# A decoder kernel's attention rebuilt: split query and key rows through DRAM, scores made by query and by key

## The chip, the cores and the metric

One core of a Trainium2 chip runs the whole kernel as one program. The metric is the device time in microseconds (us), from a profile or from a timed execution. TensorE multiplies, VectorE, ScalarE and GpSimd (POOL) do the elementwise work, SyncE (SP) issues DMAs in order of its queue.

## The reference

16 sequences of 128 tokens, width 256, 16 heads of 16. Six sublayers, each followed by a layer norm without weights:

```python
x = ln(x + attention0(x))            # stage 0 CAUSAL: biases, causal mask
x = ln(x + experts0(x, ctx, itok))   # dense experts
x = ln(x + ffn(x))                   # stage 1 SCALED: per-head sigmoid factor on q, gated output,
                                     # then top-2 routing into 8 experts
x = ln(x + attention2(x))            # stage 2 ROTARY: rotary q and k (the band covers all 128 keys)
x = ln(x + attention3(x, ctx))       # stage 3 CROSS: k and v from the context (width 128), biases
x = ln(x + experts1(x))              # 6 of 8 experts and a shared one

def attention(q, k, v):
    return softmax(q @ k.T / 4 + mask) @ v      # per sequence and head, then the output projection
```

## The kernel before

`attention(stage, prefetch)` is built four times. Each time 16 blocks (one sequence, 128 queries on the partitions) go through a pipeline of four roles in one step: `p` projects block s, `a` scores block s-1, `c` finishes block s-2, `l` does output projection and layer norm of block s-3. Every engine has its own queue, written by hand for one step (`step(p, a, c, l)`), and a hardware loop (`attention_steps`) runs four steps a pass; waits are on counting semaphores. There are 19 steps in a stage.

The 16 heads are four groups of four (HG). Products of scores use float32 values in two parts, high and low, in the type fp32r. Per block: QK and V projections (L477, L492); on ScalarE, VectorE and GpSimd the parts `kparts`, `qhigh`, `qlow` (L592, L593, L675, L747), interleaved by head in 32 columns each; twelve TensorE transposes of them (through the helper's L423); block-diagonal keys `kdiag` written from PSUM (L414); per group two products of 512 columns (L522, L523), whose scores have queries on the partitions; row maxima on VectorE (L707); 16 exponentials on ScalarE, which take the maximum as a bias (L549); 16 transposes of the probabilities to keys (L423), copied by VectorE (L703); 16 products with `v` (L538), whose ones column gives the denominator; four transposes back (`oT`, L423), reciprocal and `att` (L690, L695), two transposes, the output product (L509), residual and statistics (L714 to L723), the root on GpSimd (L752), normalise (L733). In stage 0 a mask product stands ahead of each group (L521). Stage 1 has two output products, with a gate between.

SyncE loads x four blocks ahead, issues the prefetch of later weights (in stage 0 constants, a first expert's weights and the contexts; in stage 1 `wa` and `wb`, 4 MB each; in stage 3 three of 1.25 MB) after the first four loads, and then alternates load and store. In stage 1 GpSimd begins with filling `routed` in DRAM (5.9 MB) and with splitting `bias`, before its first `xb`.

Of the kernel before, what the change touches and what calls it, by code (L numbers as in the profile page):

```python
# [58 lines left out]
class At:  # L59


    def __init__(self, stage, b, half, quarter):
        self.b, self.n, self.half, self.p, self.q = b, b + NB * stage, half, quarter % 2, quarter


def at(stage, b):
    return At(stage, b, b // 2, b % 4) if 0 <= b < NB else None


# [5 lines left out]


def attention_steps(eng, stage, step):


    for b in range(3):  # L80
        step(*(at(stage, b - back) for back in range(4)))
    with eng.Fori(0, (NB - 4) // 4) as j:
        for u in range(3, 7):
            step(*(At(stage, j * 4 + (u - back), j * 2 + (u - back) // 2, (u - back) % 4) for back in range(4)))
    for b in range(NB - 1, NB + 3):
        step(*(at(stage, b - back) for back in range(4)))


def program(nc, t, out):
    ctx = ExitStack()  # L90
    with ctx:
# [15 lines left out]
        routed = dram("routed_dram", [SLOTS * P, ROW])  # L107
        bias_parts = dram("bias_parts_dram", [E, 2, HID + D])
# [7 lines left out]
        QKB, VB, OTB, TB = bank[0], bank[1], bank[2], bank[3]  # L116
        SB = [bank[4], bank[5]]
        PTB = [bank[6], bank[7]]
# [4 lines left out]
        maskq = sb("maskq", [P, HG, P], BF16)  # L123
# [4 lines left out]
        v = [sb(f"v_{i}", [P, H, HP]) for i in range(2)]  # L128
# [31 lines left out]
        qkv_made = sem("qkv_made")  # L160
        qkT_made = sem("qkT_made")
        s_made = sem("s_made")
        probsT_made = sem("probsT_made")
        av_made = sem("av_made")
        o_made = sem("o_made")
        attT_made = sem("attT_made")
        proj_made = sem("proj_made")
        xT_kept = sem("xT_kept")
        probs_kept = sem("probs_kept")
        high_kept = sem("high_kept")  # L170
        qT_kept = sem("qT_kept")
        kT_kept = [sem(f"kT_kept_{i}") for i in range(2)]
        oT_kept = sem("oT_kept")
        attT_kept = sem("attT_kept")
        qk_kept = sem("qk_kept")
        klow_kept = sem("klow_kept")
        qlow_kept = sem("qlow_kept")
        v_kept = sem("v_kept")
        max_kept = sem("max_kept")
        probsT_kept = sem("probsT_kept")  # L180
        rden_done = sem("rden_done")
        att_kept = sem("att_kept")
        res_done = sem("res_done")
        ln_step = sem("ln_step")
        ln_done = sem("ln_done")
        xb_done = sem("xb_done")
        rstd_done = sem("rstd_done")
        kdiag_cleared = sem("kdiag_cleared")
        passed = sem("passed")

# [47 lines left out]
        row_loaded = sem("row_loaded")  # L238
        row_meta = sem("row_meta")
# [47 lines left out]
        maskf = start.enter_context(nc.sbuf_tensor("maskf", [P, P], F32))  # L287
        consts = [(ident[:], t["ident"]), (maskf[:], t["maskq"]), (wqkv[:, CAUSAL], t["wqkv"][:, CAUSAL]), (wo[:, CAUSAL], t["wo"][:, CAUSAL])]
# [11 lines left out]
        with nc.Block() as block:  # L300
# [8 lines left out]
            @block.vector  # L309
            def _(dve):  # L310

                dve.wait_ge(loaded, LOADED)
                dve.tensor_copy(identb[:], ident[:])
                dve.tensor_copy(maskq[:], maskf[:].unsqueeze(1).broadcast_to([P, HG, P]))

            @block.gpsimd
            def _(pool):
# [3 lines left out]
                for i in range(2):  # L321
                    pool.memset(v[i][:], 0.0).then_inc(init, 1)
                pool.wait_ge(init, 5)
                for i in range(2):
                    pool.memset(v[i][:, :, DK:DK + 1], 1.0).then_inc(init, 1)
                pool.wait_ge(init, 7)
# [7 lines left out]

        def attention(stage, prefetch):
# [5 lines left out]

            x = [sb(f"x_{i}", [P, D]) for i in range(2)]
            cx = [sb(f"cx_{i}", [P, P]) for i in range(2)]
            xb = [sb(f"xb_{i}", [P, D]) for i in range(4)]
            xT = sb("xT", [P, KT + 1, P])

            qk = sb("qk", [P, 2, H, DK])
            kparts, qhigh, qlow = (sb(n, [P, H, 2, DK], F32R) for n in ("kparts", "qhigh", "qlow"))  # L350
            qhT, qlT = (sb(n, [P, NG, P], F32R) for n in ("qhT", "qlT"))
            kdiag = sb("kdiag", [P, NG, HG, P], F32R)
            negmax = sb("negmax", [P, NG, HG])
            probs = [sb(f"probs_{g}", [P, HG, P]) for g in range(NG)]
            probsT = [sb(f"probsT_{i}", [P, HG, P]) for i in range(2)]
# [4 lines left out]
            y = sb("y", [P, D])  # L360
# [7 lines left out]
            lin = sb("lin", [P, H])  # L368
            tanh_q = sb("tanh_q", [P, H])
            fac = sb("fac", [P, H])  # L370
            gz = sb("gz", [P, D])
            gth = sb("gth", [P, D])
            gated = sb("gated", [P, D])
            fill = sb("fill", [P, ROW])
            bias, biash, biasl = (sb(n, [E, HID + D], dt) for n, dt in (("bias", F32), ("biash", F32R), ("biasl", F32R)))
            TL, TR = TB[:, 0:D], TB[:, D:2 * D]

            def attention_sp(sp, stage):
                src, dst = X_IN[stage], X_OUT[stage]

                def load(a):

                    wait(sp, xT_made, a.n - 1)
                    wait(sp, xb_done, a.n - 1)
                    sp.dma_start(x[a.p][:], src[bass.ds(a.b, 1)].rearrange("a p n -> (a p) n")).then_inc(x_loaded[a.p], 16)
                    if stage == CROSS:
                        sp.dma_start(cx[a.p][:], t["ctx"][bass.ds(a.b, 1)].rearrange("a p n -> (a p) n")).then_inc(x_loaded[a.p], 16)

                def store(a):
                    sp.wait_ge(ln_done, a.n + 1)  # L390
                    sp.dma_start(dst[bass.ds(a.b, 1)].rearrange("a p n -> (a p) n"), xo[a.p][:]).then_inc(x_stored[a.p], 16)

                for b in range(4):
                    load(at(stage, b))
                for to, what in prefetch:
                    sp.dma_start(to, what).then_inc(big_loaded, 16)
                with sp.Fori(0, (NB - 4) // 2) as j:
                    for u in range(2):
                        load(At(stage, j * 2 + (4 + u), j + 2, u))
                        store(At(stage, j * 2 + u, j, u))  # L400
                for b in range(NB - 4, NB):
                    store(at(stage, b))
                prefetched[0] += 16 * len(prefetch)
                wait(sp, big_loaded, prefetched[0])
                for i in range(2):
                    sp.wait_ge(x_stored[i], 16 * (NB // 2) * (stage + 1) + 16)

            def x_count(a, stage):

                return (a.half + 1) * (32 if stage == CROSS else 16) + 16 * (NB // 2) * stage  # L410

            def keep_kT(copy, r):
                rows = slice(HP * r, HP * (r + 1))
                return copy(kdiag[rows, :, r, :], QKB[rows, :].rearrange("p (g k) -> p g k", g=NG))  # L414

            def stored(l):

                return l.half * 16 + 16 * (NB // 2) * stage + 16

            def attention_pe(pe, stage):  # L420
# [5 lines left out]
                def step(p, a, c, l):  # L426
                    if a:

                        def heads(q):
                            return lambda g: q[:, HG * g:HG * (g + 1)].bitcast(F32).rearrange("p h a d -> p (h a d)")  # L430

                        pe.wait_ge(klow_kept, a.n + 1)
                        transposes(QKB, heads(kparts), NG, qkT_made)
                        pe.wait_ge(v_kept, a.n + 1)
                        pe.wait_ge(high_kept, 2 * a.n + 2)
                        transposes(VB, heads(qhigh), NG, qkT_made)
                    if l:
                        pe.wait_ge(att_kept, l.n + 1)
                        transposes(TL, lambda k: att[:, k * P:(k + 1) * P], KT, attT_made)
                    if a:  # L440
                        pe.wait_ge(qlow_kept, a.n + 1)
                        wait(pe, oT_kept, a.n - 1)
                        transposes(OTB, heads(qlow), NG, qkT_made)
                    if c:
                        probs_to_keys(c, 0)
                        probs_to_keys(c, 1)
                    if l and stage != SCALED:
                        product(l, wo[:, stage], proj_made)
                    if l and stage == SCALED:
                        product(l, gatew, gate_made)  # L450
                    if p:
# [3 lines left out]
                        if stage == CROSS:  # L455
                            pe.transpose(VB[:, KT * P:(KT + 1) * P], cx[p.p][:], ident[:])
# [1349 lines left out]
```

## Time and profile before

| | us |
|---|---|
| median of 3 runs | 1725.94 (1720.92 to 1726.95) |
| the profiled execution | 1720.96 |
| its span | 1719.1 |
| PE / DVE / ACT / POOL busy | 1495.5 / 1192.0 / 786.6 / 420.0 |
| mean granted TensorE clock | 0.941 |

Busy times are unions of an engine's instructions over the span. A TensorE record's length includes pipeline latency that the next one overlaps, so pieces are read from start to start. The clock is a share of 2.4 GHz.

### The profile page before, as it was taken

The page shows a single profiled execution, that of the slowest core. Times are in us where ns is not written, and L with a number is a line of the kernel's source. Part 1 is how long each engine was busy: PE and PEld are TensorE (multiplying, and loading weights), DVE is VectorE, ACT ScalarE, POOL GpSimd, SP SyncE. Part 2 cuts the span into 40 slices and gives each one's busy share as a digit, 9 for nine tenths or more (in the row PEclk, how much of TensorE's full clock was granted, in tenths as well). Part 3 has the DMA queues.
Part 4 walks back from the last instruction along what each step waited for, and adds up shares of the span by engine and source line. Part 5 has one row for each costly group of instructions (what it writes and reads, how often), then busy time and mean ns, then how long its engine had stood idle before and what let it go on. Part 6 is the DMA issues. An engine that isn't in the chain of part 4 may idle for free. (4 is left out here: it accounts for less than half of the span.)

```text
span 1719.1 us, 32058 instructions
## 1 busy us (share of the span) xinstructions
PE 1495.5 (87%) x9738; PEld 1121.9 (65%) x9761; DVE 1192.0 (69%) x2551; ACT 786.6 (46%) x2075; POOL 420.0 (24%) x522
## 2 busy tenths in 40 slices
PE   6999979999999849999745888599997999779997
PEld 4666669998899726666542444366664677468886
DVE  4888854555454728888622777599995999757777
ACT  4676621222222127777412433477764777523332
POOL 2121131111020022232214777222111222160000
PEclk9999989999999969999857999799997999879999
DMA  5200030001000163000033221000003001010000
GB/s 171 87 23 20 16 105 25 25 12 37 12 25 0 37 256 124 19 18 18 13 134 101 57 61 44 16 20 18 24 16 122 24 31 31 18 35 1 26 13 25
DMA packets 52524, 79.97 MB, mean 47 GB/s; under 512 B 9044, under 2 KB 41813, under 8 KB 51676
## 3 DMA queue, kind: packets, MB, share of 16 engines
q1 hardware_dynamic: 48476, 66.51, 11.8%
q0 software_dynamic: 3968, 12.48, 1.9%
q8 instruction: 40, 0.66, 0.2%
q14 instruction: 40, 0.33, 0.1%
HBM read 53.93 MB, written 25.95 MB: 46 GB/s over the span
## 5 line engine op out<-in xcount | busy, mean ns | idle before, releaser
L549 ACT ACTIVATE probs<-bank,negmax 128x128 f32<-128x128 f32 x1024 | 288.3, 385 | 81.1 <-DVE negmax L707 74.9
L747 POOL TENSOR_TENSOR qlow<-qk,qhigh 128x512 fp32r<-128x512 f32 x64 | 85.1, 1330 | 531.9 <-ACT qhigh L593 531.9
L943 ACT ACTIVATE hid_high<-bank 128x512 fp32r<-128x512 f32 x128 | 76.5, 598 | 273.9 <-PE bank L897 273.9
L707 DVE TENSOR_REDUCE negmax<-bank 128x4 f32<-128x512 f32 x256 | 171.9, 685 | 33.5 <-PE bank L523 32.2
L973 DVE SCALAR_TENSOR_TENSOR hid_low<-bank,hid_high 128x512 fp32r<-128x512 f32 x128 | 87.5, 689 | 141.1 <-ACT hid_high L943 138.8
L703 DVE COPY probsT<-bank 128x512 f32<-128x512 f32 x256 | 169.4, 684 | 14.5 <-PE bank L423 12.7
L423 PE MATMUL bank<-ident,probs 128*128 128x128 f32 x1024 | 150.3, 280 | 0.0
L911 PE MATMUL bank<-wb_high,hid_high 128*128 128x256 f32 x512 | 144.3, 282 | 0.0
L913 PE MATMUL bank<-wb_high,hid_low 128*128 128x256 f32 x512 | 144.2, 282 | 0.0
L912 PE MATMUL bank<-wb_low,hid_high 128*128 128x256 f32 x512 | 144.1, 281 | 0.0
L522 PE MATMUL bank<-kdiag,qhT 128*128 128x512 f32 x256 | 131.5, 514 | 3.0 <-ACT probs L549 2.4
L423 PEld LDWEIGHTS bank<-ident,probs 128*128 128x128 f32 x1024 | 111.5, 141 | 25.4 <-issue 21.0
L538 PE MATMUL bank<-probsT,v 128*32 128x128 f32 x2048 | 99.4, 283 | 3.2 <-DVE probsT L703 1.2
L538 PEld LDWEIGHTS bank<-probsT,v 128*32 128x32 f32 x2048 | 43.1, 108 | 90.0 <-issue 63.6
L523 PE MATMUL bank<-kdiag,qlT 128*128 128x512 f32 x256 | 101.5, 397 | 0.0
L895 PE MATMUL bank<-xT_high,wa_high 128*128 128x512 f32 x256 | 101.2, 395 | 0.0
L896 PE MATMUL bank<-xT_low,wa_high 128*128 128x512 f32 x256 | 101.0, 395 | 0.0
L897 PE MATMUL bank<-xT_high,wa_low 128*128 128x512 f32 x256 | 101.0, 395 | 0.0
L477 PE MATMUL bank<-wqkv,xT 128*128 128x512 f32 x192 | 96.5, 627 | 2.8 <-ACT xT L573 2.8
L912 PEld LDWEIGHTS bank<-wb_low,hid_high 128*128 128x128 f32 x512 | 96.5, 188 | 1.3
L911 PEld LDWEIGHTS bank<-wb_high,hid_high 128*128 128x128 f32 x512 | 96.4, 188 | 1.3
L913 PEld LDWEIGHTS bank<-wb_high,hid_low 128*128 128x128 f32 x512 | 96.4, 188 | 0.0
(266 smaller groups left out, 3433.3 us busy)
## 6 DMA issues: line engine op xcount, KB each, us to landing
x_dram<-xo SPq DMA_DIRECT2D x48, 128.0 KB, 1.7
x<-x_dram SPq DMA_DIRECT2D x48, 128.0 KB, 2.0
routed_dram<-fill POOLq DMA_DIRECT2D x1, 5934.0 KB, 19.0
t_row<-routed_dram SPq DMA_DIRECT2D x23, 258.0 KB
w_raw<-in_wa SPq DMA_DIRECT2D x8, 512.0 KB, 3.5
w_raw<-in_wb SPq DMA_DIRECT2D x8, 512.0 KB, 3.5
wa<-in_wa SPq DMA_DIRECT2D x1, 4096.0 KB, 12.2
wb<-in_wb SPq DMA_DIRECT2D x1, 4096.0 KB, 23.3
```

The source lines that it names most:

```text
L423: ins = pe.transpose(dst[:, k * P:(k + 1) * P], src_of(k), ident[:])
L522: pe.matmul(s[:], qhT[:, g, :], kdiag[:, g], start=stage != CAUSAL, stop=False)
L523: pe.matmul(s[:], qlT[:, g, :], kdiag[:, g], start=False, stop=True).then_inc(s_made, 1)
L538: ins = pe.matmul(OTB[HP * r:HP * (r + 1), g * P:(g + 1) * P], v[c.p][:, HG * g + r, :], probsT[g % 2][:, r, :], start=True, stop=True, sk ...
L549: ins = act.activation(probs[g][:, r, :], SB[g % 2][:, r * P:(r + 1) * P], ACT.Exp, bias=negmax[:, g, r:r + 1])
L703: dve.tensor_copy(probsT[g % 2][:].rearrange("p r q -> p (r q)"), PTB[g % 2][:]).then_inc(probsT_kept, 1)
L707: dve.tensor_reduce(negmax[:, g, :], SB[g % 2][:].rearrange("p (r k) -> p r k", r=HG), AX.X, ALU.max, negate=True).then_inc(max_kept, 1)
L895: pe.matmul(z[:], wah[u][:, k, w], xTh[:, k, cols(g)], start=k == 0, stop=False)
L896: pe.matmul(z[:], wah[u][:, k, w], xTl[:, k, cols(g)], start=False, stop=False)
L911: pe.matmul(o, hidh[i % 2][:, c, w], wbh[u][:, c, :], start=c == 0, stop=False)
L912: pe.matmul(o, hidh[i % 2][:, c, w], wbl[u][:, c, :], start=False, stop=False)
L913: ins = pe.matmul(o, hidl[i % 2][:, c, w], wbh[u][:, c, :], start=False, stop=c == HC - 1)
```

## The change

The loop is unrolled in Python: 21 steps a stage, with six roles: `p` (block s), `h` (s-1), `a` (s-2), `c` (s-3), `l` (s-4), `m` (s-5). The order of the queues in a step is new. What is done to a block:

- p: transposes of x, QK and V projections; the q and k rows are left unsplit in `raw` (in stage 2 GpSimd makes them, in stage 1 q is scaled and k copied).
- h: four transposes of `raw` give rows by (head, dim) in PSUM; ScalarE copies the high part, VectorE subtracts the low one. SyncE puts both to a DRAM buffer `parts` in five DMAs, and fetches them back in eight: 48 rows (16 dims x three parts) for each half of the partitions, plain for one operand and on a block diagonal of two heads for the other, once with q plain (`qpl`, `kdi`), once with k plain (`kpl`, `qdi`).
- a: scores by query, two products of 256 columns a group; four row maxima; their transpose; high and low part of it (`mTh`, `mTl`), which SyncE puts in four DMAs as rows 48 and 49 (112, 113) of `qdi`, where `kpl` has ones.
- c: scores by key with the maximum subtracted by those rows; four exponentials of 512 columns straight to `pT`; products with v as before.
- l, m: as before, with normalise in the step after.

ScalarE issues the prefetch, two DMAs a step from step 3. Filling and bias splitting run on GpSimd in step 8 of stage 0. `wb` is loaded in `routing`, which waits for it. VectorE clears four tensors of 128x2048 at the start of a stage, GpSimd four of 128x1024.

```diff
+                def pair_products(to, g, plain, diag, mask, inc):
+                    beta, up = g // 2, g % 2
+                    for v_ in range(2):
+                        q = 2 * up + v_
+                        n = slice(beta * P, (beta + 1) * P)
+                        o = to[:, v_ * D:(v_ + 1) * D]
+                        if stage == CAUSAL:
+                            pe.matmul(o, identb[:], mask[:, 0:2, :], start=True, stop=False)
+                        ins = pe.matmul(o, plain[:, q, n], diag[:, :, q, n], start=stage != CAUSAL, stop=True)
+                    ins.then_inc(inc, 1)
...
+            def attention_sp(sp):
...
+                    if a1:
+                        put_parts(a1)
+                    if s >= 1 and at(s + 1):
+                        load(at(s + 1))
+                    if a2:
+                        forms(a2, st_made, kpl, qdi, 1, t_form)
+                    if a1:
+                        forms(a1, s_made, qpl, kdi, 0, s_form)
+                    if a2:
+                        put_max(a2)
+                    if a5:
+                        store(a5)
...
+                def forms(a, made, plain, diag, which, done):
+
+                    i = a.p
+                    sp.wait_ge(parts_out[i], 80 * (a.u + 1))
+                    if a.b >= 2:
+                        sp.wait_ge(made, 4 * a.n - 4)
+                    for j in range(2):
+                        rows = slice(64 * j, 64 * j + 48)
+                        sp.dma_start(plain[i][rows].bitcast(F32), part_rows(i, which, j)).then_inc(done[i], 16)
+                        sp.dma_start(diag[i][rows, j].bitcast(F32), part_rows(i, 1 - which, j)).then_inc(done[i], 16)
...
+                def put_max(a):
+
+                    i = a.p
+                    sp.wait_ge(mTh_kept, a.n + 1)
+                    sp.wait_ge(mTl_kept, a.n + 1)
+                    for j in range(2):
+                        for k, m in enumerate((mTh, mTl)):
+                            row = 64 * j + 48 + k
+                            sp.dma_start(qdi[i][row:row + 1, j].rearrange("a q (b n) -> a (q b) n", b=2).bitcast(F32),
+                                         m[i][8 * j:8 * j + 8].bitcast(F32)).then_inc(m_put[i], 16)
...
-            attention(SCALED, [(wa[:], t["wa1"]), (wb[:], t["wb1"])])
-            routing(posu, meta, se)
+            attention(SCALED, [(wa[:, k], t["wa1"][:, k]) for k in range(KT)])
+            wb = scope.enter_context(nc.sbuf_tensor("wb", [P, E, HC, D], F32))
+            routing(posu, meta, se, wb)
```

TensorE's queue for one step is now (waits in brackets): raw transposes (h); oT transposes (l); x transposes (p); scores 0, 1 (a) [forms of a]; att transposes (l) [att]; scores by key 0, 1 (c) [forms and maxima of c]; output product (l) [attT]; scores 2 (a); values 0 (c); scores 3 (a); QK projection (p); scores by key 2, values 1, scores by key 3 (c); in stage 1 gated transposes (l); V projection (p); maxima transposed (a); values 2 (c); in stage 1 the second output product (l); values 3 (c). ScalarE's: high part (h), xT (p), exponential 0 (c), attT (l), exponentials 1 to 3 (c), in stages 1 and 2 the V copy, `mTh` (a), oT (c), prefetch. VectorE's: normalise (m), low part (h), reciprocal and att (l), maxima 0, 1, 2 (a), residual (l), maximum 3, projected rows (p), statistics (l), V bias in stages 0 and 3, `mTl` (a); in stage 1 residual and statistics come after `mTl`.

## Rows read from the trace of the kernel before

**Rows 1.** Busy time by stretch: attention stages 0 to 3 whole, then steady stage 1.
```profile
core 0: us, PE busy (x) PEld busy (x) DVE busy (x) ACT busy (x) POOL busy (x), PEclk, DMA share, GB/s
9.00:222.00 213.00, 200.12 (x1450) 134.33 (x1472) 172.00 (x321) 138.24 (x401) 42.62 (x48) 0.99 0.18 57
605.00:860.00 255.00, 210.95 (x1504) 144.62 (x1504) 191.82 (x401) 155.50 (x464) 70.38 (x88) 0.92 0.20 74
1084.00:1300.00 216.00, 197.31 (x1408) 126.64 (x1408) 183.35 (x353) 141.00 (x417) 42.60 (x48) 0.96 0.06 19
1300.00:1501.00 201.00, 181.22 (x1424) 130.64 (x1424) 171.65 (x321) 137.99 (x400) 42.65 (x48) 0.95 0.14 47
671.00:819.00 148.00, 138.47 (x1038) 97.73 (x1037) 131.26 (x277) 107.23 (x323) 44.34 (x56) 1.00 0.06 20
```

**Rows 2.** Address moves ahead of each block's store, stages 0 to 3 (first, last start).
```profile
L391 SPq MOVE x_dram<-xo x11: 29/29/29, 65.9 to 187.6; - x11
...
L391 SPq MOVE xr_dram<-xo x12: 29/29/29, 671.0 to 818.5; - x12
...
L391 SPq MOVE x_dram<-xo x12: 29/29/29, 1131.5 to 1264.5; - x12
...
L391 SPq MOVE x_dram<-xo x12: 29/29/29, 1341.9 to 1466.5; - x12
```

**Rows 3.** TensorE's timeline, one step of stage 2: start, length (us).
```profile
1155.45 1.04 PE L423 MATMUL bank<-ident,probs 128*128 128x128 f32 x8
1156.33 1.03 PE L509 MATMUL bank<-wo,attT 128*128 128x256 f32 x4
1157.19 0.38 PE L423 MATMUL bank<-ident,x 128*128 128x128 f32 x2
...
1159.56 1.88 PE L477 MATMUL bank<-wqkv,xT 128*128 128x512 f32 x4
1161.37 0.43 PE L538 MATMUL bank<-probsT,v 128*32 128x128 f32 x8
1161.73 0.66 PE L423 MATMUL bank<-ident,probs 128*128 128x128 f32 x4
1162.14 0.48 PE L522 MATMUL bank<-kdiag,qhT 128*128 128x512 f32 x1
...
1162.69 1.02 PE L492 MATMUL bank<-wqkv,xT 128*128 128x256 f32 x4
1163.64 0.99 PE L538 MATMUL bank<-probsT,v 128*32 128x128 f32 x16
```

**Rows 4.** TensorE's timeline in the expert stage: 256-column products back to back.
```profile
302.32 0.28 PE L912 MATMUL bank<-wb_low,hid_high 128*128 128x256 f32 x1
302.44 0.28 PE L913 MATMUL bank<-wb_high,hid_low 128*128 128x256 f32 x1
```

**Rows 5.** Groups of instructions by line and shape: busy us, mean ns of one.
```profile
L943 ACT ACTIVATE hid_high<-bank 128x512 fp32r<-128x512 f32 x128 | 76.5, 598 | 273.9 <-PE bank L897 273.9
...
L707 DVE TENSOR_REDUCE negmax<-bank 128x4 f32<-128x512 f32 x256 | 171.9, 685 | 33.5 <-PE bank L523 32.2 <-issue 0.3
...
L695 DVE TENSOR_TENSOR att<-bank,rden 128x256 f32<-128x256 f32 x64 | 27.2, 424 | 2.2
...
L735 DVE MEMSET kdiag<- 128x2048 f32 x4 | 7.1, 1765 | 13.4 <-PEq L1221 6.1 <-PEq L839 3.9 <-PEq L782 2.7
```

**Rows 6.** DMA issues (KB, us to landing), SyncE's issue times, a stretch of 1 KB packets.
```profile
x_dram<-xo SPq DMA_DIRECT2D x48, 128.0 KB, 1.7
...
L1080 SPq DMA_DIRECT2D rows<-xr_dram x4: 401/504/1644, 861.8 to 864.5; - x4
...
870.00:874.00 4.00, 4.00 (x36) 4.00 (x36) 0.19 (x1) 1.66 (x3) 0.00 (x0) 0.93 1.09 357
```

**Rows 7.** Waits in the first part of stage 1: us in total, times, longest.
```profile
PE bank L423 <- POOL qlow L747: 15.6, 2, 15.3
```

**Rows 8.** A stretch of the routed experts, columns as in group 1.
```profile
950.00:963.00 13.00, 11.20 (x42) 6.30 (x41) 9.70 (x33) 5.26 (x14) 9.41 (x15) 1.00 0.23 65
```

More of the change, by code:

```diff
@@ L74, in wait @@
     eng.wait_ge(sem, value)
[L77 to L86, printed above, removed]
 def program(nc, t, out):
@@ L367, in attention @@
             tmpb = sb("tmpb", [P, 2 * D])
[L368 to L375, printed above, removed]
-            TL, TR = TB[:, 0:D], TB[:, D:2 * D]
-            def attention_sp(sp, stage):
+            if stage == SCALED:
+                lin, tanh_q, fac = (sb(n, [P, H]) for n in ("lin", "tanh_q", "fac"))
+                gz, gth, gated, nrm, nrg = (sb(n, [P, D]) for n in ("gz", "gth", "gated", "nrm", "nrg"))
@@ new lines, in attention, with at, part_rows @@
+            if stage == CAUSAL:
+                fill = sb("fill", [P, ROW])
+                bias, biash, biasl = (sb(n, [E, HID + D], dt) for n, dt in (("bias", F32), ("biash", F32R), ("biasl", F32R)))
+            XV, QK, SB, PT, OTB, TB = bank[0], bank[1], bank[2:4], bank[4:6], bank[6], bank[7]
+            TL, TR = TB[:, 0:D], TB[:, D:2 * D]
+            def at(b):
+                return Bt(stage, b) if 0 <= b < NB else None
+            def part_rows(i, which, j):
+                return parts[i].rearrange("(q j d) s n -> j (d s) q n", q=4, j=2)[j][:, :, which * D:(which + 1) * D]
@@ L395, in attention_sp @@
[L395 to L404, printed above, removed]
+                    sp.dma_start(dst[a.b], xo[a.p][:]).then_inc(x_stored[a.p], 16)
@@ L405, in attention_sp @@
+                for a in (at(NB - 1),):
+                    pass
                 for i in range(2):
                     sp.wait_ge(x_stored[i], 16 * (NB // 2) * (stage + 1) + 16)
[L408 to L414, printed above, removed]
@@ L424, in transposes, with product @@
                     ins.then_inc(inc, 1)
-                def step(p, a, c, l):
-                    if a:
[L429 to L436, printed above, removed]
+                def product(l, w, inc):
+                    wait(pe, res_done, l.n)
+                    for k in range(KT):
+                        ins = pe.matmul(TR, attT[:, k, :], w[:, k, :], start=k == 0, stop=k == KT - 1)
+                    ins.then_inc(inc, 1)
@@ new lines, in attention_pe @@
+                for s in range(STEPS):
+                    p, h, a, c, l = (at(s - k) for k in range(5))
+                    if h:
+                        pe.wait_ge(raw_kept, h.n + 1)
+                        transposes(QK, lambda k: raw[:, k * P:(k + 1) * P], 4, parts_made)
+                    if l:
+                        pe.wait_ge(oT_kept, l.n + 1)
+                        wait(pe, res_done, l.n)
+                        transposes(TB, lambda k: oT[:, k, :], NG, o_made)
+                    if p:
+                        pe.wait_ge(x_loaded[p.p], x_count(p))
+                        wait(pe, v_kept, p.n)
+                        if stage == CROSS:
+                            pe.transpose(XV[:, KT * P:(KT + 1) * P], cx[p.p][:], ident[:])
+                        transposes(XV, lambda k: x[p.p][:, k * P:(k + 1) * P], KT, xT_made)
+                    if a:
+                        scores(a, 0)
+                        scores(a, 1)
@@ L449, in step @@
[L449 to L460 removed]
+                    if c:
+                        scores_by_key(c, 0)
+                        scores_by_key(c, 1)
@@ L606, in attention_act @@
[L606 to L621 removed]
+                    if s >= 3:
+                        for to, what in later[:2]:
+                            act.dma_start(to, what).then_inc(big_loaded, 16)
+                        later = later[2:]
@@ L626, in step @@
                     if a:
-                        row_max(a, 0)
+                        row_max(a, 2)
+                    if l and stage != SCALED:
+                        residual(l)
                     if l and stage == SCALED:
```

650 lines of the change are left out of this document (331 added, 319 removed).

## The prediction

> **What bounds the kernel now.** Read first the busy time by stretch, for where the change acts: four attention stages of 213, 255, 216 and 201 us, 885 of 1719 us [rows 1]. In them TensorE is busy 94, 83, 91 and 90% of the time, VectorE 81, 75, 85 and 85%, ScalarE under 70%. Then the moves ahead of the stores, which give a step (one block of 128 queries): 121.7/10 = 12.17 us, 147.5/11 = 13.41, 133.0/11 = 12.09 and 124.6/11 = 11.33 [rows 2]. In the steady part TensorE fills the step: even in stage 1 it is 138 of 148 us [rows 1]. So attention is now a queue of TensorE's work, with few waits in it. Then TensorE's own timeline, for what each piece costs [rows 3].
>
> **What the change takes off TensorE.** Twelve transposes of the parts become four of the raw rows, sixteen of probabilities vanish, one of the maxima is added: 23 fewer. Eight start-to-start take 0.88 us, 0.11 each [rows 3]: -2.5 us a step. The scores now exist twice: eight groups of two 256-column products instead of four of two 512-column ones. A 512 group is 1162.14 to 1162.69, 0.55 us [rows 3]; a 256-column product follows another in 0.12 [rows 4], and the first also pays the weight load that nothing covers, so a new group is 0.24 to 0.44; I take 0.33, 8 x 0.33 = 2.6 against 2.2: +0.4. Stage 0 has a mask product of 256 columns before each of the 16; its row is not here, and I take 0.05 each, between nothing and the 0.12 of a 256-column product: +0.1 net against the masks removed, up to +1.9. TensorE's work is then about 10 us in stages 0 and 2, 10.3 in stage 1 and 9 in stage 3. If that were the step, 15 steps of four stages would return some 130 us.
>
> **Why I don't forecast that.** ScalarE loses the sixteen exponentials with a bias for four of 512 columns (0.60 each [rows 5]), VectorE four copies of 512 columns (0.69, as the reduction of that width [rows 5]), GpSimd the low part. None of these bound before. What is new is a ring that closes once a step. The product by key 0 needs row maxima through SyncE; the transpose of those maxima stands on TensorE behind the products by key and the V projection of the same step. Its length is A + B, whatever TensorE's busy time.
>
> A, from key product 0 to the maxima's transpose, stage 2. Two key groups 0.66 are hidden: the output product behind them waits for attT, which ScalarE copies only after exponential 0. 0.33 + 0.60 + 0.4 + handovers 0.3 = 1.65. Then product 0.86 (1156.33 to 1157.19), QK 1.81, V 0.95, two value groups 0.72, four score groups 1.32 [rows 3]: A = 7.3 us. Stage 3 has a K and V projection of half the depth, less 0.9: 6.4. Stage 0: masks in the groups behind the wait, 4 to 6 x 2 x 0.05 to 0.12, taken as 0.8: 8.1.
>
> B, from the transpose to the next key product 0, on two roads.
> Road one: result 0.3, ScalarE's small copy 0.25, VectorE's small subtraction 0.3 (estimates below the 0.42 of a 256-column one [rows 5]), then four DMA issues and one landing. An issue takes 0.40 to 0.50 (once 1.6), a 128 KB store lands 1.7 after issue [rows 6]; these are 4 KB and SBUF to SBUF, not shown, so 1.0 (no DRAM) to 2.2. I take 1.75: 0.1 + 3 x 0.5 + 1.75 = 3.35. B1 = 4.2, and 4.5 in stages 1 and 2, where the V copy sits before the small copy on ScalarE.
> Road two: value groups 0.7, oT copy 0.6, high copy 0.6, low part 0.69, reciprocal and att 0.8, att transposed 0.25, handovers 0.45: 4.1. TensorE has only about 2.9 us of work in this time, so over 1 us a step stands idle. In stage 0 ScalarE issues two prefetch DMAs a step between the oT copy and the high copy, 2 x 0.45: road two is 5.0 there and sets B.
>
> Steps: stage 0 8.1 + 5.0 = 13.1 (+0.9 on before); stage 2 7.3 + 4.6 = 11.9 (-0.2); stage 3 6.4 + 4.3 = 10.7 (-0.6).
> Stage 1 closes another ring: its second output product stands behind the maxima's transpose and waits for the gated copy, so it ends 1.5 us later. Then residual 0.42, statistics 0.8, GpSimd's root 0.6, normalise 0.4, low part 0.69 (VectorE's queue puts it behind normalise), reciprocal and att 0.8, transposes 0.25, handovers 0.8: 4.75. A there is 7.65 with the gated transposes. 7.65 + 1.5 + 4.75 = 13.9 (+0.5).
>
> **Ends of a stage.** Before: stage less 15 steps, 31, 54, 35 and 31 us [rows 1, 2]. After: four clears of 128x2048 at 1.77, 7.1 us [rows 5], where one ran, ahead of VectorE's first addition; maximum 0 comes some 24 us in (rotary projection 3, parts out and back 9, scores 5); the last steps, without projection, are 7 shorter; from the last maximum to the last store 16.5: 33, 36, 35, 32. Stage 1 loses its hole: TensorE waited 15.3 us for a low part that GpSimd made only after the filling of the routed rows [rows 7]; both fill and bias now run inside stage 0. What they cost there: 5.9 MB of filling and some 8 MB of prefetch share the engines with the parts. A step moves 0.79 MB out and 1.57 MB back, in 1 KB pieces, plus load and store, 2.6 MB; such pieces go at 357 GB/s [rows 6], 7.4 us of a 13 us step. The forms have 3 us of slack before scores need them, so I take +8 in stage 0, +2 and +3 for the weights of stages 1 and 3; with no slack it would be 40 in all. wb is moved into routing's wait for its own rows, nothing; unhidden 12.
>
> Sum: stage 0 33 + 15 x 13.1 + 8 = 237.5 (+24.5); stage 1 36 + 208.5 + 2 = 246.5 (-8.5); stage 2 35 + 178.5 = 213.5 (-2.5); stage 3 32 + 160.5 + 3 = 195.5 (-5.5); more constants +1. Together +9: 1719.1 becomes 1728 of span. The profiled execution took 1720.96 with 1.9 around the span, 5 below the shown median of 1725.94: 1735 as a median.
>
> **The price of a DMA, by row and page.** The 1.7 us of a 128 KB store is nearly all fixed, since 128 KB at 357 GB/s are 0.4 [rows 6]. The Trainium skill (DMA: Bandwidth & Descriptors, Anatomy of one DMA) puts the fixed part at about 2.0 us, most of it the write receipt. By it the puts would land 0.25 later, 30 x 0.25 = 8 us in stages 2 and 3, a sum of 1743. The row is shorter and decides.
>
> **Rivals.**
> *The rings have cover, faster.* The small puts land in 1.0 us, handovers are half, attT is never late. For it: VectorE and ScalarE become lightly loaded. Against: the order of the queues above. Each step 1.4 us shorter, 60 x 1.4 = 84: 1651. It decides against me from 0.4 us a step.
> *The transfers back bound the step.* The 48 rows of a form reach one half of the partitions, and its rate may be half: 1.57 MB at 178 GB/s is 8.8 us, and forms land 4.4 later. Two steps then hold one landing (6 us to the first form's issue, 8.8, landing 1.5) and 8.3 of TensorE: 24.7/2 = 12.4 in stage 2, 12.1 in stage 3, nothing in the others: +29, 1764. The Trainium skill (SBUF — State Buffer, Door 1: The DMA port swizzle) says that partitions 0 to 31 and 32 to 63 share ports, from which the half rate would follow; no row here shows it.
> *SyncE's issues bound the step.* 19 a step (20 in stage 3) at 0.45 are 8.6 to 9.0 us; should the eight three-dimensional ones cost 0.85, between the median 0.50 and the 1.6, they are 11.8 to 12.2, and with 1.2 for the puts' own wait and 0.1 of slack the step is 13.1 in stages 0 to 2 and 13.5 in stage 3: 15 x (0 + 0 + 1.2 + 2.8) = +60, 1795. For it the 1.6 in the row [rows 6], against it the median.
> *The clock falls.* A TensorE that waits more could be put at 1.2 GHz. At 11.2 busy of 13.0 us the granted clock stays 1.00 [rows 8], 2.4 GHz; the share would be near 84%. Half the clock doubles 10 us of work, of which some 8 lie on the ring: 60 x 8 = 480 if always, 1783 if a tenth of the time.
>
> **Chances.** Forecast 0.42 (1705 to 1765), cover 0.28 (1640 to 1700), transfers 0.12, issues 0.14, clock 0.04. A change under 0.5% (8.6 us) is what a measurement of this kernel can't tell from none; the forecast straddles that edge. Faster 0.37, same 0.18, slower 0.45. Range 1660 to 1805.
>
> **What would show it.** Steps, from one store to the next: 13.1, 13.9, 11.9, 10.7. Ahead of key product 0, TensorE waiting for the puts in stages 2 and 3, for att in 0 and 1; ahead of the output product, for attT; stage 1 without its hole. Wrong if TensorE's busy share in the steady part stays over 93% (cover), if the queue of SyncE has no waits left, or if the scores wait for the forms.

## The result, and the profile after

The changed kernel takes 1980.14 us (median of 4 runs, 1978.51 to 1984.75) against 1725.91: ratio 1.148, 95% interval 1.145 to 1.151. I had forecast 1735 with a range of 1660 to 1805. The profiled execution has a span of 1978.9 us, 251 over the 1728 of the sum, and a mean granted clock of 0.851 (before 0.941).

Busy time by stretch, as in [rows 1]: the four stages whole, then steady stages 0 and 3.

```profile
core 0: us, PE busy (x) PEld busy (x) DVE busy (x) ACT busy (x) POOL busy (x), PEclk, DMA share, GB/s
10.00:312.00 302.00, 213.50 (x1424) 139.18 (x1424) 113.91 (x244) 71.35 (x147) 32.06 (x46) 0.83 0.87 188
697.00:978.00 281.00, 207.32 (x1264) 132.90 (x1264) 137.04 (x308) 89.95 (x224) 48.69 (x70) 0.84 0.78 167
1202.00:1480.00 278.00, 194.50 (x1168) 126.42 (x1168) 122.88 (x260) 75.02 (x161) 44.87 (x54) 0.78 0.80 153
1482.00:1760.00 278.00, 184.03 (x1184) 131.26 (x1184) 117.95 (x244) 69.99 (x144) 25.19 (x38) 0.75 0.83 171
94.00:138.00 44.00, 36.88 (x264) 24.82 (x265) 18.93 (x42) 12.31 (x25) 4.89 (x7) 0.88 1.03 195
...
1566.00:1726.00 160.00, 110.61 (x792) 80.26 (x792) 74.71 (x163) 46.59 (x96) 12.28 (x20) 0.82 0.91 182
```

TensorE is busy 66 to 74% of a stage and VectorE 38 to 49%. VectorE lost work: 492 us busy in the four stages for 719 before. TensorE runs about 13% fewer products there and is yet busy as long as before, 799 us for 790, and the stages grew by 26 to 89 us. Two columns moved. The DMA engines had a share of 0.06 to 0.20 in [rows 1] and now have 0.78 to 0.87; in the steady parts they are as good as full, at 165 to 195 GB/s. The granted clock was 0.92 to 0.99 and is 0.75 to 0.84.

The maxima's transposes in stages 0 to 3 (64 in all), first and last start. They take the part of [rows 2], one a step.

```profile
L564 PE MATMUL bank<-ident,negmax x16: 272/272/273, 40.2 to 292.2; 128*16 128x128 f32 x16
L564 PE MATMUL bank<-ident,negmax x16: 272/272/273, 728.5 to 949.5; 128*16 128x128 f32 x16
L564 PE MATMUL bank<-ident,negmax x16: 270/272/273, 1232.9 to 1458.5; 128*16 128x128 f32 x16
L564 PE MATMUL bank<-ident,negmax x16: 271/272/421, 1511.4 to 1738.2; 128*16 128x128 f32 x16
```

This cuts a stage in three. From its first load to the first maxima there are 30 to 31 us. The fifteen intervals take 252, 221, 226 and 227 us, 925 in all, where the forecast had 729. From the last maxima to the last store there are 19, 28, 21 and 21 us.

A form is one of the eight fetches of a block, 48 rows of 4 KB. The longest waits, on TensorE and on SyncE: us in total, times, longest.

```profile
PE bank L475 <- DMA k_diag<-parts_dram: 122.3, 36, 6.6
PE bank L474 <- DMA k_diag<-parts_dram: 40.0, 14, 8.3
...
PE bank L464 <- ACT attT L598: 32.7, 55, 0.7
...
SPq L418 <- DVE max_low L755: 279.9, 60, 12.0
```

TensorE waits for forms in about 50 of 64 steps, which the prediction named as a sign that it is wrong. SyncE waits 280 us itself, so its issues do not bound the steps in general. The time-line of one long step of stage 3, TensorE and then SyncE:

```profile
1603.42 0.27 PE L564 MATMUL bank<-ident,negmax 128*16 128x128 f32 x1
...
1605.57 0.38 PE L458 MATMUL bank<-ident,x 128*128 128x128 f32 x2
1611.80 1.22 PE L475 MATMUL bank<-k_diag,q_plain 128*128 128x256 f32 x4 [5.85 <-DMA k_diag<-parts_dram]
...
1599.94 0.38 SPq L411 DMA_DIRECT2D k_plain<-parts_dram  x1
...
1603.28 0.44 SPq L412 DMA_DIRECT2D k_diag<-parts_dram  x1
1604.37 0.64 SPq L422 DMA_DIRECT2D q_diag<-max_high  x1
1605.05 0.64 SPq L422 DMA_DIRECT2D q_diag<-max_low  x1
```

Eight forms, 1.57 MB, are issued from 1599.94 on and the last is used at 1611.80: 11.9 us, 132 GB/s, other transfers between them. Such a step of 17 to 19 us alternates with one of 11.0 to 12.6, which finds its forms landed. From issue to landing, and the duration of the maxima's issues (least, median, most, ns), against [rows 6]:

```profile
q_plain<-parts_dram SPq DMA_DIRECT2D x128, 192.0 KB, 6.8
k_diag<-parts_dram SPq DMA_DIRECT2D x128, 192.0 KB, 7.5
k_plain<-parts_dram SPq DMA_DIRECT2D x128, 192.0 KB, 5.0
q_diag<-parts_dram SPq DMA_DIRECT2D x128, 192.0 KB, 5.5
...
L422 SPq DMA_DIRECT2D q_diag<-max_high x128: 623/635/1559, 41.2 to 1740.9; - x128
```

### The profile page after: what moved, and what is told of

It is laid out like the page before. It is cut to its first block and busy times, and to the rows that moved or that the text cites. A ratio compares the mean times of both kernels' runs of the same rounds, so it can differ in the third digit from the quotient of the medians.

```text
span 1978.9 us, 28030 instructions
## 1 busy us (share of the span) xinstructions
PE 1506.6 (76%) x8992; PEld 1117.0 (56%) x8993; DVE 963.8 (49%) x2212; ACT 520.9 (26%) x1069; POOL 375.4 (19%) x502
## 5 line engine op out<-in xcount | busy, mean ns | idle before, releaser
L578 ACT ACTIVATE probsT<-bank 128x512 f32<-128x512 f32 x256 | 153.6, 601 | 583.7 <-PE bank L475 583.3
L475 PE MATMUL bank<-k_diag,q_plain 128*128 128x256 f32 x512 | 163.3, 424 | 123.5 <-DMA k_diag<-parts_dram 122.3
L475 PEld LDWEIGHTS bank<-k_diag,q_plain 128*128 128x128 f32 x512 | 113.0, 258 | 157.5 <-DMA k_diag<-parts_dram 131.8
L475 PE MATMUL bank<-q_diag,k_plain 128*128 128x256 f32 x512 | 149.8, 392 | 22.0 <-issue 21.9
L794 POOL TENSOR_TENSOR rstd<-var,minus_half 128x1 f32<-128x1 f32 x64 | 35.2, 550 | 692.7 <-DVE var L684 692.7
L475 PEld LDWEIGHTS bank<-q_diag,k_plain 128*128 128x128 f32 x512 | 100.6, 232 | 57.5 <-issue 56.2
L464 PE MATMUL bank<-wo,attT 128*128 128x256 f32 x256 | 102.1, 537 | 24.2 <-ACT attT L598 22.4
L546 PE MATMUL bank<-wqkv,xT 128*128 128x512 f32 x192 | 114.3, 726 | 5.0 <-DVE qk_low L706 3.6
L500 PE MATMUL bank<-probsT,v 128*32 128x128 f32 x2048 | 112.8, 311 | 1.9 <-ACT probsT L578 1.7
L464 PEld LDWEIGHTS bank<-wo,attT 128*128 128x128 f32 x256 | 58.9, 255 | 47.4 <-ACT attT L598 35.2
```

Source lines behind the costliest of these rows:

```text
L464: ins = pe.matmul(TR, attT[:, k, :], w[:, k, :], start=k == 0, stop=k == KT - 1)
L475: ins = pe.matmul(o, plain[:, q, n], diag[:, :, q, n], start=stage != CAUSAL, stop=True)
L500: ins = pe.matmul(OTB[HP * r:HP * (r + 1), g * P:(g + 1) * P], v[c.b % 4][:, HG * g + r, :], pT[g][:, r, :], start=True, stop=True, skip_g ...
L546: ins = pe.matmul(QK[:], xT[:, k, :], wqkv[:, stage, k, 0:2 * D], start=k == 0, stop=k == KT - 1)
L578: act.activation(pT[g][:].rearrange("p r q -> p (r q)"), PT[g % 2][:], ACT.Exp, scale=float(DK) ** -0.5).then_inc(pT_kept, 1)
```

## The experiments

Two theories stood at first. One is that the transfers back set the step. Two is that the ring of the forecast does, and is longer than I had it. Times with a ratio are medians of four runs; the others are one execution each. The kernel before took 1721 to 1726 us beside them, so differences of 5 us or less between kernels say nothing.

**The transfers by themselves.** A kernel of DMAs alone, with forms' pieces of 1 KB.

> Not the reference's computation: x is copied to the output, and in front of it SyncE issues six series of 16 transfers, each series waited for: 48 rows x 4 KB to partitions 0 to 47 alone; the same, two to partitions 0 to 47 and two to 64 to 111 in turn, as the forms are issued; 96 rows x 2 KB to partitions 0 to 95; 128 rows x 1 KB in; 128 rows out; sixteen 4 KB puts of eight 512 B pieces into one partition, each waited for alone; and at last 48-row transfers to the low half from SyncE's queue beside as many to the high half from ScalarE's. All pieces of the first four are 1 KB. Theory 'half rate by destination' (a transfer to 48 partitions of one half reaches half of the ways in): 175 to 185 GB/s for the first two series, 260 to 360 for the 96 rows, 330 to 360 for the 128 rows and for the two queues together. Rival 'piece size or reading back': all series of 1 KB pieces near 350 here, since nothing freshly written is read; the forms' 160 to 190 GB/s would then be DRAM's. The put: 1.7 from issue to landing as the forecast took, or 2.2 and more.

Stretches of each series: 48 rows to the lower half; alternating halves on one queue; 96 rows; 128 rows in; 128 rows out; the halves on two queues.

```profile
1.00:23.00 22.00, 0.00 (x0) 1.00 1.04 143
23.20:43.20 20.00, 0.00 (x0) 1.00 1.00 157
43.30:57.80 14.50, 0.00 (x0) 1.00 0.91 217
57.90:67.70 9.80, 0.00 (x0) 1.00 0.70 214
67.80:77.00 9.20, 0.00 (x0) 1.00 0.69 229
107.40:121.70 14.30, 0.00 (x0) 1.00 0.95 220
```

The last two columns are the engines' share and GB/s. With full engines a form goes at 143/1.04 = 138 to 157 GB/s, and 128 rows at 214/0.70 = 306. That is half the rate, as the rival said, even when the halves alternate. The 96 rows reach 217/0.91 = 238: 64 of them lie in the lower half, and if these pass at 157, all 96 pass at 235, so it is the half that counts and not the number of rows. Two queues give 220/0.95 = 232. The Trainium skill (SBUF — State Buffer, Door 1: The DMA port swizzle) derives such a half from the ports that partitions 0 to 63 share; the measurement agrees in the ratio. Sixteen puts of 4 KB, each awaited, took 28.5 us, 1.78 each.

**Forms only twice.** They are fetched for blocks 0 and 1 of a stage; later blocks use those.

```
                     if a.b >= 2:
                         sp.wait_ge(made, 4 * a.n - 4)
+                        return
```

> The changed kernel, but the forms are brought back only for blocks 0 and 1 of a stage, so later blocks are scored with old rows; every wait but those on the missing transfers stays, and so do the parts written out and the maxima's puts. Theory 'the transfers back bound the step': steps of 15.3, 14.3, 14.7, 14.5 us fall to the rings' 12 to 13.5, and the time to 1740 to 1820 us; no wait of TensorE on k_diag; the granted clock of the stages rises from 0.8 to over 0.95. Rival 'the ring through the maxima and handovers are longer than summed': the steps stay over 14 and the time over 1900.

1871.5 us: -109. Beyond the first two blocks the waits for forms are gone, and yet 146 us of the loss stay. The time lies between the ranges of the two theories, and so, narrowly, do the steps of 13.6 us in stage 2.

**Puts only twice too**, on the kernel with forms twice (`put_max` returns for `a.b >= 2`; later blocks use old maxima).

> As the run before, and the maxima's rows too are put only for blocks 0 and 1 (old maxima for old scores). Theory as forecast (the puts' road is 4.2 to 4.5 us and the other road 4.1): 5 to 25 us less than the run before, from stages 2 and 3 alone. Rival 'the puts are a long road of their own' (each issue shows 0.64 us, not 0.5, so the road is some 0.6 longer than summed, and more if the landing is slower): 40 us less and more.

1779.2 us, -92, the rival's 40 and more. Only the road through att (road two of the prediction) is left. In stage 2 a step is 11.0, and B, from the maxima's transpose to key product 0, is 3.94 us (I had 4.1):

```profile
1232.79 0.27 PE L567 MATMUL bank<-ident,negmax 128*16 128x128 f32 x1
...
1236.73 0.73 PE L478 MATMUL bank<-q_diag,k_plain 128*128 128x256 f32 x4
```

**Puts only twice, all forms.**

> The changed kernel with all its transfers of forms, and the row maxima put for the first two blocks of a stage only. Without the forms' transfers this edit was worth 92 us (1871.5 to 1779.2). If the transfers back set the step, the road of the puts lies beside them and the edit brings under 30 us here, 1950 to 1980. If both act one behind the other, it brings 80 to 95, 1885 to 1900.

1909.1 us, -71 of the 92, so ring and transfers mostly add up. In stage 2 steps of 12.1 and 19 us alternated in the changed kernel; now it is 11.0 and 16.5.

**The clock.** The profile of the kernel with forms twice, steady stage 2, shows what else is in its step of 13.6 us. TensorE's time-line of one:

```profile
1293.61 0.44 PE L459 MATMUL bank<-ident,att 128*128 128x128 f32 x2 [0.85 <-DVE att L717]
1294.92 0.71 PE L476 MATMUL bank<-q_diag,k_plain 128*128 128x256 f32 x4 [0.88 <-issue]
1296.35 1.62 PE L465 MATMUL bank<-wo,attT 128*128 128x256 f32 x4 [0.71 <-ACT attT L599]
...
1299.51 2.26 PE L547 MATMUL bank<-wqkv,xT 128*128 128x512 f32 x4
...
1303.49 0.27 PE L565 MATMUL bank<-ident,negmax 128*16 128x128 f32 x1
...
1308.55 0.71 PE L476 MATMUL bank<-q_diag,k_plain 128*128 128x256 f32 x4 [0.87 <-issue]
```

A, from key product 0 to the transpose, is 8.57 us, not 7.3: the output product takes 1.62 and the projection 2.26, where [rows 3] have 1.03 and 1.88. They come behind three waits of 0.7 to 0.9 us. The granted clock (third column from the end) of this step, first A and then B:

```profile
1294.90:1303.50 8.60, 7.86 (x41) 5.07 (x41) 3.40 (x7) 2.56 (x5) 0.27 (x1) 0.80 0.34 114
1303.50:1308.60 5.10, 3.15 (x35) 2.22 (x33) 3.90 (x9) 2.06 (x5) 2.21 (x3) 1.00 0.08 25
```

So part of A runs at 1.2 GHz. The test puts products that nobody reads into these waits:

```
+def idle_products(n):
+    for k in range(n):
+        pe.matmul(OTB[:, 0:D], identb[:], maskq[:, 0:2, :], start=True, stop=True)
```

A first try used fp32 products and was too large.

> The kernel whose forms come back for the first two blocks of a stage only (1871.5 us, steps of 13.6 us in stage 2 and 11.6 in stage 3), with products that nobody reads put where TensorE stood waiting: six ahead of the wait for att, six behind the transposes of att, five ahead of the output product, about 0.12 us each. Theory: the clock. In each step of stage 2 TensorE waits three times for 0.7 to 0.9 us within 2.7 us, and the output product and the projection behind them take 1.6 and 2.3 us where 1.1 and 1.8 were read before; the granted clock of a step is 0.87. If these waits cost the clock, the idle products restore it: clock 1.00 in the steady part, steps 11.9 in stage 2 and 10.7 in stage 3, 1871 becomes 1815 to 1840. Rival: the ring itself is 13.6 long and the slow products lie in slack; then the steps stay, and with some idle products on the path the time is 1870 to 1900.

2050.5 us: 34 records a step took 7.8 us and lay on the ring. The same on the full kernel, with twelve more, took 2349.3 us, where 1920 to 1950 was expected. The short ones:

> The idle products again, now bf16 products of 256 columns, 5, 5 and 4 of them, on the kernel with forms for two blocks only (1871.5 us). In the run before, 34 records of fp32 a step took 7.8 us and lay on the ring, though the slow products were gone (projection 1.88 against 2.26 us). Those of bf16 take an estimated 0.11 each, so 0.55, 0.55 and 0.45 beside waits of 0.85, 0.88 and 0.71. Theory, the clock: step of stage 2 from 13.6 to 11.9 to 12.3, stage 3 from 11.6 to 11.0, time 1820 to 1840. Rival: the short waits do not cost the clock, the step stays 13.6: 1865 to 1875.

1830.5 us, -41. Work was added and the kernel became faster. In steady stage 2 the clock is 1.00 and the step 12.1, with A 7.02 and B 5.06; B is what it was, so all of the gain in a step lies in A:

```profile
1262.84 0.71 PE L476 MATMUL bank<-q_diag,k_plain 128*128 128x256 f32 x4 [0.33 <-issue]
...
1264.27 1.13 PE L465 MATMUL bank<-wo,attT 128*128 128x256 f32 x4 [0.26 <-ACT attT L611]
...
1266.26 1.88 PE L559 MATMUL bank<-wqkv,xT 128*128 128x512 f32 x4
...
1269.86 0.27 PE L577 MATMUL bank<-ident,negmax 128*16 128x128 f32 x1
...
1274.92 0.71 PE L476 MATMUL bank<-q_diag,k_plain 128*128 128x256 f32 x4 [0.34 <-issue]
```

The Trainium skill (TensorE: Matmul & The Clock Gate, A second HAM failure mode: psum-queue depth-cycling) tells of a kernel whose short idles between groups of products make the clock swing; the trace agrees, with a granted clock of 0.87 and a step of 13.6 us against 1.00 and 12.1. On the full kernel:

> The changed kernel with its whole work and the short idle products (bf16, 5, 5 and 4 a step), which brought 41 us where the forms' transfers were out of the way. In the changed kernel every second step of stages 2 and 3 contains a wait of 5 to 6 us for the forms, longer than the idle products. Theory, the transfers set the pace of a pair of steps and the clock costs little beside them: 1965 to 1980. Rival, the clock acts in every step: 1930 to 1945, by the same 41 us.

1964.5 us, ratio 1.142 (1.138 to 1.146): only 16 come back (11 by the ratios). The steps of stage 2 still alternate 12.1 and 18.9, so beside the waits for forms the clock is not what binds.

**Puts on two queues.** ScalarE issues the two puts of `mTh` right behind its copy.

```
+act.wait_ge(mTh_kept, a.n + 1)
+for j in range(2):
+    row = 64 * j + 48
+    act.dma_start(qdi[a.p][row:row + 1, j]..., mTh[a.p][8 * j:8 * j + 8]...).then_inc(m_put[a.p], 16)
```

> The kernel with forms for two blocks only (1871.5 us), the two puts of the high maxima issued by ScalarE right behind its copy of them instead of by SyncE. SyncE's road becomes two issues shorter (1.3 us at 0.64 each), ScalarE's copy of oT two issues later (1.3 us). In stage 2 the puts are issued until 1293.7 and the key product begins at 1294.9, while att is there at 1293.6, 0.9 us ahead. If the roads are level to a microsecond, the step changes by -0.2 to +0.5 us, 1860 to 1900. If the puts' road alone closes the ring and att has slack: -1.0 us a step or more, under 1825.

1818.0 us, -54, so the first alternative, level roads, fell. The step of stage 2 is 11.8, with the clock at 1.00, and that of stage 3 is 10.8 to 10.9:

```profile
1274.86 0.27 PE L564 MATMUL bank<-ident,negmax 128*16 128x128 f32 x1
...
1277.63 0.66 PE L458 MATMUL bank<-ident,oT 128*128 128x128 f32 x4 [1.04 <-ACT oT L638]
...
1279.66 0.72 PE L475 MATMUL bank<-q_diag,k_plain 128*128 128x256 f32 x4
...
1275.61 1.28 ACTq L633 DMA_DIRECT2D q_diag<-max_high  x2
```

B is 4.80, only 0.26 shorter than 5.06. The split made road one shorter, and road two longer: the two issues (1.28 us) stand ahead of ScalarE's copy of oT, TensorE waits for that copy, and road two, 3.94 with the puts away, now closes the ring at 4.80. In stage 2 the rest of the gain is the clock, which stays up once the wait ahead of key product 0 is gone: A is 7.03 again. Compared with the idle products (12.1), the ring alone is worth 0.3 us of a step. Stage 2 gave 25 of the 54 us. Stage 0 gave 15, though its steady step grew from 12.9 to 13.5: it lost one of its two steps of 20 us and other irregular ones, for a cause that stays open. On the full kernel:

> The changed kernel with its whole work, the puts of the high maxima issued by ScalarE. Taking the puts away altogether brought 71 us here (1980.1 to 1909.1), the split brought 53 where the forms' transfers were out of the way. Theory, ring and transfers act one behind the other: 1930 to 1945. Rival, the transfers set the step: 1970 to 1985.

1943.6 us, ratio 1.129 (1.125 to 1.134), -37: ring and transfers act one behind the other. And with the upper halves of the forms on ScalarE's queue as well:

> As the run before, and of each form the upper half (rows 64 to 111) comes back on ScalarE's queue, issued behind exponential 1, and the lower half on SyncE's. Alone on the chip, two queues moved 3.1 MB in 14.3 us where one took 20 to 22. Theory: the form's rate is halved because the transfers in flight reach one half of the partitions at a time, so two queues together give it back; the forms are then under the step's other work, steps 13.5, 14.1, 11.9 and 11.0, and the time is 1830 to 1860. Rival: the rate is set by the engines as a whole; then within 15 us of the run before.

1894.8 us, ratio 1.099 (1.095 to 1.103): -49, so the halves in flight together do help inside the kernel, but less than I expected. In stage 2 every fourth step is still 14.9, and stage 3 still alternates 10.8 and 16.4.

**Half the bytes.** k_plain and q_diag hold what k_diag and q_plain hold, so GpSimd copies them (four copies of 48x1024, 1.04 us each) and only one pair of forms comes from DRAM. This kernel leaves nothing out.

```
+for j in range(2):
+    r = slice(64 * j, 64 * j + 48)
+    pool.tensor_copy(kpl[i][r], kdi[i][r, j]).then_inc(t_kept, 1)
+    pool.tensor_copy(qdi[i][r, j], qpl[i][r]).then_inc(t_kept, 1)
```

> The whole computation, with half of the forms' traffic: q_plain and k_diag come from DRAM as before; k_plain and q_diag, which hold the same rows, are copied from them on GpSimd in four copies of 48x1024, estimated 1.2 us each. Traffic of a step: 0.79 MB out, 0.79 back at half rate, 0.26 of load and store: 2.2 + 4.4 + 0.7 = 7.3 us. Theory 'the transfers back bound the step': the steps fall to 12 to 13.5 and the time to 1740 to 1830 us, still not below the kernel before, as the rings set them. Rival 'rings': over 1900. Rival 'TensorE's work is left as the bound': under 1690.

1881.7 us, ratio 1.095 (1.090 to 1.100), -98. Steady steps are 12.8 in stage 0, 13.5 in stage 2 and 11 to 14 in stage 3, nearly those of the kernel with forms twice (12.9, 13.6, 11 to 13): half the bytes are enough to free the step of the forms. It stays above the expected 1830 because of what is left there too, the ring and a clock of 0.88. With attT copied ahead of exponential 0 and the puts split, two edits that were not told apart:

> The kernel with the second pair of forms copied by GpSimd (1881.7 us), and on it two edits of the ring: the puts of the high maxima issued by ScalarE, and attT copied ahead of exponential 0. The output is complete. On the kernel with hardly any forms the split puts were worth 53 us (1871.5 to 1818.0), because the clock stayed up with the shorter ring. Theory: half the forms' bytes no longer bound the step, so the ring does, and the same comes back: 1820 to 1840. Rival: the copies on GpSimd, each waited, have become the ring; then 1865 to 1885.

1785.1 us, ratio 1.035 (1.030 to 1.041), below the expectation; steps 12.8, 13.2, 11.1 and 10.1, the clock 1.00 in steady stage 2.

**The irregular steps.** In this last kernel stage 0 has two steps in a row of 18.0 and 24.4 us, where the rows are filled.

> The kernel with copied forms, split puts and attT first (1785.1 us), and the filling of the routed rows (5.9 MB) and the bias issued at the end of stage 0 (step 18, when no forms are in flight) instead of step 8. Theory: the filling costs stage 0 the excess of the two steps in which it runs, 18.0 and 24.4 us against 12.8, so 17 us, and behind the last forms it is hidden but for a few: 1766 to 1775. Rival: these steps are long because of the small prefetches that fall on them, which stay; then 1780 to 1790.

Both became 12.8, but behind the stage TensorE now waited 18.7 us for the first expert's input, where it had waited 8.6, and stage 1 began only 5 us sooner: 1779.4 us, ratio 1.034 (1.027 to 1.041), not told apart from the run before. Most of the filling had been moved, not hidden. Then two queues for the remaining forms:

> As the run before, with the upper halves of the two remaining forms on ScalarE's queue, behind exponential 1. GpSimd's copies wait for k_diag 140 us in all. Theory: with halves in flight at the same time the forms are sooner back, GpSimd's waits fall and the two last irregular steps of each stage with them: 5 to 20 us below the run before. Rival: ScalarE's wait for the parts delays its other work, 0 to 20 us above it.

1767.1 us, ratio 1.025 (1.020 to 1.030), the lowest of all, and still slower than before. Its fifteen intervals take 718 us, under the 729 of the forecast; what is over lies outside them, 24 us of it ahead of the first maxima. It has steps of 16 to 23 us where large prefetches fall. In stage 1 SyncE waits 11.7 us for the parts to land, which it issued right behind 4 MB of `wa` on ScalarE's queue, and that step takes 22.7 us for 12.5.

With one prefetch a step instead of two, 8 to 15 us were expected back, or under 4 if the same bytes cost the same. It gave 1768.3, ratio 1.028 (1.023 to 1.033), no gain. In stage 0 there was one: ScalarE's second issue stood on road two, the steady step fell from 12.8 to 12.0 and the fifteen intervals from 199 to 184. But the transfers left over were issued behind the last step, and TensorE then waited 31.8 us for the first expert's input instead of 18.8.

Last, idle products in the first steps of each stage:

> The kernel with copied forms, attT first, split puts, the filling moved and two queues (1767.1 us), with idle bf16 products in the first four steps of each stage: 30 ahead of the first transposes of x, 24, 14 and 6 ahead of the raw transposes, 8 ahead of the first two projections, 12 ahead of the first query product. There the projection of queries and keys takes 3.6 to 3.8 us in each of the first three steps of stage 2, against 1.88 in its steady steps. Theory: the start of a stage, 30 us to the first maxima where I forecast 24, is long because TensorE runs it at 1.2 GHz; with the clock up it loses 3 x 1.8 us and a few tenths more, and the four stages together 16 to 24: 1743 to 1752. Rival: the start is set by SyncE, the forms' landing and GpSimd, and the projections lie beside them: 1760 to 1770.

1770.6 us, ratio 1.026 (1.024 to 1.028), no gain. In stage 2 the first two projections are at 1.88 and 1.95 us, but the first idle products held the transposes of x back by 2.1, and the third projection, behind the wait for the forms, is slow again:

```profile
1137.66 0.38 PE L457 MATMUL bank<-ident,x 128*128 128x128 f32 x2
...
1138.76 1.88 PE L554 MATMUL bank<-wqkv,xT 128*128 128x512 f32 x4
...
1157.31 0.73 PE L474 MATMUL bank<-k_diag,q_plain 128*128 128x256 f32 x4 [2.96 <-DMA k_diag<-parts_dram]
...
1159.54 3.44 PE L554 MATMUL bank<-wqkv,xT 128*128 128x512 f32 x4
...
1163.82 0.27 PE L572 MATMUL bank<-ident,negmax 128*16 128x128 f32 x1
```

From these transposes to the first maxima it is 26.2 us, where the run with two queues had 28.7. In stages 0, 1 and 3 this stretch is 2.3, 6.0 and 1.1 shorter, in stage 1 with all three projections at 1.9. So the clock is worth 12 us of the four starts, which the idle products ahead of them took back. What the other parts of the chain cost stays open.

## Why the prediction was wrong

What it read of the kernel before held, and so did the structure: a ring A + B bounds the step where nothing else does. With the transfers away and the clock up (short idle products) stage 2 has A 7.02 (7.3 forecast) and B 5.06 (4.6); the steps of stages 0 to 3 are 12.9, 13.8, 12.1 and 11.0 against 13.1, 13.9, 11.9 and 10.7. These failed:

- **"such pieces go at 357 GB/s [rows 6], 7.4 us of a 13 us step. The forms have 3 us of slack".** This is the step that decided. The 357 was read where a transfer fills all 128 partitions; a form reaches 48 of one half. 1.57 MB at 138 to 157 GB/s are 10 to 11.4 us, and with parts, load and store the DMA engines are full. Taking forms away returned 109 us where my allowance for contention was 13. I had this as a rival at 0.12 with 178 GB/s, in two stages and for 29 us; it acts in all four, at a lower rate.
- **The clock, at 0.04.** I judged it by TensorE's busy share (84%) and a stretch with nearly that share (11.20 of 13.00) at 1.00 [rows 8]. With three waits of 0.7 to 0.9 us close together the clock was 0.87. It was worth 41 us with the transfers away and 11 to 16 beside them.
- **The puts: "0.1 + 3 x 0.5 + 1.75 = 3.35".** An issue of a maximum takes 0.64, not 0.50; the landing was right (1.78 with issue and wait). That makes B 0.4 longer where road one closes the ring, about 6 us in each of stages 2 and 3. The 2.0 us that the prediction quotes from the Trainium skill (DMA: Bandwidth & Descriptors, Anatomy of one DMA) is stated there for transfers issued by GpSimd; these are SyncE's and took less. The sum also used 4.6 and 4.3 for B, 0.1 above the roads as added up, which is 3 us in all.
- **Ends of a stage.** 24 us to maximum 0 became 30 to 31, and 16.5 behind the last became 19 to 28: 26 + 24 us over four stages. The three projections of stage 2's start take 3.6 to 3.8 us, not 1.88: I had costed work at the clock of the steady part. The last run puts 12 of the 26 us down to the clock; the rest, and what is over behind the last maxima, is not explained.
- **Contention "+8 in stage 0".** The filling alone lengthened two steps of stage 0 by 17 us. With short idle products the intervals of stage 0 are 24 us over the forecast and those of stage 3 are 21; most of it is in steps of 17 to 20 us, with filling or large prefetches.
- **The rivals were priced one at a time.** Each was +29 to +60 alone, and the range ended at 1805, where one of them would. Transfers and clock were true together: the transfers cost 109 us and not 29, the clock then 41, near its price of 48. That leads from 1980 to 1830.5, still 95 over the forecast: 53 in the intervals and most of the rest at the ends of the stages. Even the sum of my three prices would have given only 1872, so the range failed by a size as well as by the addition.

SyncE's issues as a bound were rightly set aside: those of forms take 0.44 us. Only in the step with the filling, where they take 1.2 to 1.3 us, does SyncE issue without a pause for 17.6 us (138.5 to 156.1 in the changed kernel).

## What to carry to other kernels

Before trusting a transfer rate, look at which partitions the row was measured on: here a transfer to 48 rows of one half ran at half the rate of one to 128 (138 to 157 GB/s against 306), and two queues with one half each gave some of it back (232). A ring that closes once a step leaves short waits on TensorE, and here these cost a second time through the clock; cheap products in the waits show whether that is so. Cost the first and last steps of a pipeline at the durations that such steps have in the trace. When several rivals can be true at once, give the range their sum. And when a step is shortened by moving issues to another engine, look for the road that they now stand on.

## What the hardware showed unexpectedly

- Adding 14 unread bf16 products a step made a kernel 41 us faster (1871.5 to 1830.5, one execution each).
- Transfers to the two halves of the partitions moved at 157 GB/s when they alternated on one queue and at 220 GB/s when each half had its own.
- A 4 KB transfer between SBUF tiles with a three-dimensional destination takes 0.64 us to issue, longer than the 192 KB form (0.44).
- While GpSimd's 5.9 MB filling runs in stage 0 of the changed kernel, issues on SyncE take 1.2 to 1.3 us instead of 0.45.
